# A fused two-layer transformer kernel: where the expert stage ends and the next layer norm begins

### What does this kernel compute?

```python
# layer 0, from its attention on
hidden = hidden + attn @ o_w.T
tok = rmsnorm(hidden, ffn_norm_w).reshape(T, D)
combine = ...                       # [T, 8], weights of the top 2 experts
eg = jnp.einsum('td,eid->eti', tok, wg)
eu = jnp.einsum('td,eid->eti', tok, wu)
eo = jnp.einsum('eti,edi->etd', silu(eg) * eu, wd)
layer0 = hidden + jnp.einsum('te,etd->td', combine, eo)
x = x + layer0
# layer 1
x1 = _ln(x) * (1.0 + scale1) + shift1
qkv = x1 @ qkv_w + qkv_b
...
```

### What was edited?

The last three slices of the expert stage, not the last two, are run half by half: units 16 to 18 are slices 8, 9, 10 for the first token half, units 19 to 21 the same for the second. The sum of x and the attention residual is made in units 4 to 7, between the two weighings of a unit, and after the stage only the expert sum is added. The first half's residual add and layer-norm statistics stand between the two weighings of units 20 and 21. GpSimd makes for these four tiles, besides the root, the product -mean x root, so that ScalarE can apply the norm as scale and bias (`apply1`). TensorE turns tiles 0 and 1 before the last unit's down product, and the number of dummy matmuls goes from 64 (14, 14, 6, 14, 16) to 26 (6, 20). ScalarE splits weight pieces 4 and 5 after the first unit of projections, not before. The buffers `z` and `mt` lie 2 D further on.

```diff
-               + [(m, c) for m in range(SS, MI - 2) for c in range(CHUNKS)]
-               + [(m, c) for c in range(CHUNKS) for m in range(MI - 2, MI)])
+               + [(m, c) for m in range(SS, MI - SS) for c in range(CHUNKS)]
+               + [(m, c) for c in range(CHUNKS) for m in range(MI - SS, MI)])
...
 # GpSimd
+            def rstd_ln(t):
+                pool.wait_ge(s_lnst, t + 1)
+                if t >= CT:
+                    inv_root(stat[:, 32 + t:33 + t], bst[:, t, 7:8], 1, 1.0, 1e-6, s_lrstd)
+                    return
+                r = stat[:, 32 + t:33 + t]
+                link(G.tensor_scalar(r, bst[:, t, 7:8], 1.0, 1e-6, ALU.mult, ALU.add))
+                link(G.tensor_tensor(r, r, half[:, 0:1], ALU.pow))
+                G.tensor_scalar(stat[:, t:t + 1], bst[:, t, 6:7], r, -1.0, ALU.mult, ALU.mult).then_inc(s_lrstd, 1)
+            for t in range(CT):
+                rstd_ln(t)
+            for t in range(CT):
+                mod_lo(t, t, mt[:, t % 2, :], s_xn1_ready)
...
 # ScalarE
+            def apply1(t):
+                act.wait_ge(s_lrstd, t + 1)
+                if t >= 2:
+                    act.wait_ge(s_zT, t - 1)
+                A(z[:, t % 2, :], xres[:, t, :], ACT.Identity, scale=stat[:, 32 + t:33 + t],
+                  bias=stat[:, t:t + 1]).then_inc(s_z_ready, 1)
+            apply1(0)
+            apply1(1)
             hidden_hi(NM - 1)
...
-            act.wait_ge(s_hm_used, NM)
-            for i in range(RAWS, WSLOTS):
-                piece_hi(NPROJ + i, i % RAWS, i)
-            for t in range(CT + 1):
-                if t < CT:
-                    take_x1(t)
-                if t >= 1:
-                    mod_hi(t - 1, t - 1, mt[:, (t - 1) % 2, :])
+            take_x1(0)
+            take_x1(1)
+            apply1(2)
+            mod_hi(0, 0, mt[:, 0, :])
+            apply1(3)
+            mod_hi(1, 1, mt[:, 1, :])
+            take_x1(2)
+            mod_hi(2, 2, mt[:, 0, :])
+            take_x1(3)
+            mod_hi(3, 3, mt[:, 1, :])
...
-            TAKEN = ((), (6, 7, 8), (9,), (10, 11, 12), (13, 14, 15), (16, 17), (18,), ())
+            TAKEN = ((4, 5), (6, 7, 8), (9,), (10, 11, 12), (13, 14, 15), (16, 17), (18,), ())
...
 # VectorE
             def residual1(a):
-                dve.wait_ge(s_hm_used, NM - CHUNKS * (CHUNKS - 1 - c))
+                dve.wait_ge(s_hm_used, (UNIT[MI - 1, 0] + 1, NM)[c])
+                dve.wait_ge(s_xh, a + 1)
                 t2 = slice(2 * a, 2 * a + 2)
-                link(V.tensor_tensor(hid[:, t2, :], ps[:, a, :].rearrange("p (b n) -> p b n", b=2), hid[:, t2, :], ALU.add))
-                V.tensor_tensor(xres[:, t2, :], xres[:, t2, :], hid[:, t2, :], ALU.add).then_inc(s_x1_ready, 1)
+                V.tensor_tensor(xres[:, t2, :], ps[:, a, :].rearrange("p (b n) -> p b n", b=2), xres[:, t2, :],
+                                ALU.add).then_inc(s_x1_ready, 1)
...
+                weigh_hi(n)
+                if 4 <= n < 4 + CT:
+                    if n == 4:
+                        dve.wait_ge(ld_xtok, 16)
+                    t2 = slice(2 * n - 8, 2 * n - 6)
+                    V.tensor_tensor(xres[:, t2, :], xres[:, t2, :], hid[:, t2, :], ALU.add).then_inc(s_xh, 1)
+                if n == NM - 2:
+                    residual1(0)
+                    ln1_stats(0)
+                    ln1_stats(1)
+                if n == NM - 1:
+                    residual1(1)
+                    ln1_stats(2)
+                weigh_lo(n)
+            ln1_stats(3)
+            for t in range(CT):
+                ln1_modulate(t)
+            for t in range(CT, TILES + 2):
...
 # TensorE, in the expert loop
                 if n >= 3:
                     moe_down(n - 2)
+                if n == NM:
+                    pe.wait_ge(s_hu_ready, NM)
+                    turn_z(0)
+                    turn_z(1)
...
-            pe.wait_ge(s_x1_ready, 1)
-            for t in range(CT):
-                keep_warm((14, 14, 6, 14)[t], 0)
-                turn_z(t)
-            keep_warm(16, 0)
             pe.wait_ge(s_x1_ready, 2)
+            turn_z(2)
+            keep_warm(6, 0)
+            turn_z(3)
+            keep_warm(20, 0)
             for u in range(U):
                 proj1(u)
```

More of the change, by code:

```diff
@@ L166, in build_program @@
         zx = work[:, 16 * BANK:16 * BANK + 6 * D]
-        z = zx[:, 0:2 * D].rearrange("p (r n) -> p r n", r=2)
-        mt = zx[:, 2 * D:4 * D].rearrange("p (r n) -> p r n", r=2)
+        z = zx[:, 2 * D:4 * D].rearrange("p (r n) -> p r n", r=2)
+        mt = zx[:, 4 * D:6 * D].rearrange("p (r n) -> p r n", r=2)
         mt2 = zx[:, 0:4 * D].rearrange("p (r n) -> p r n", r=4)
@@ L317, in build_program @@
         s_x1_ready = sem("x1_ready")
+        s_xh = sem("xh")
         s_z_ready = sem("z_ready")
@@ L605, in mod_lo @@
                                 f32(act_hi[:, :, t * P:(t + 1) * P]), ALU.subtract).then_inc(done_sem, 1)
[L607 to L613, removed]
+            def rstd_ln(t):
[12 more added lines that the diff above has]
+            for t in range(CT, TILES + 2):
+                if t < TILES:
+                    rstd_ln(t)
+                if t >= CT + 2:
+                    mod_lo(t - 2, t - 2, mt[:, t % 2, :], s_xn1_ready)
             for i in range(RAWS, NP1 - 1):
@@ L939, in _ @@
                 for i in TAKEN[u]:
-                    used_sem, count = piece_free(i)
+                    used_sem, count = piece_free(i) if i >= WSLOTS else (s_hm_used, NM)
                     act.wait_ge(used_sem, count)
@@ L1224, in _, with weigh_hi @@
             add_h(EARLY)
-            def weigh(n):
+            def weigh_hi(n):
                 m, c = MOE[n]
@@ L1237, in weigh, with weigh_lo @@
                                 ALU.mult).then_inc(s_hm32, 1)
+            def weigh_lo(n):
                 dve.wait_ge(s_hm_hi, n + 1)
@@ L1240, in weigh @@
                                 ALU.subtract).then_inc(s_hm_ready, 1)
[L1242 to L1256, removed]
+            def weigh(n):
+                weigh_hi(n)
+                weigh_lo(n)
             def residual1(a):
                 c = 2 * a // CT
-                dve.wait_ge(s_hm_used, NM - CHUNKS * (CHUNKS - 1 - c))
+                dve.wait_ge(s_hm_used, (UNIT[MI - 1, 0] + 1, NM)[c])
+                dve.wait_ge(s_xh, a + 1)
                 t2 = slice(2 * a, 2 * a + 2)
-                link(V.tensor_tensor(hid[:, t2, :], ps[:, a, :].rearrange("p (b n) -> p b n", b=2), hid[:, t2, :], ALU.add))
-                V.tensor_tensor(xres[:, t2, :], xres[:, t2, :], hid[:, t2, :], ALU.add).then_inc(s_x1_ready, 1)
+                V.tensor_tensor(xres[:, t2, :], ps[:, a, :].rearrange("p (b n) -> p b n", b=2), xres[:, t2, :],
+                                ALU.add).then_inc(s_x1_ready, 1)
             def ln_stats(src, t, done_sem):
@@ L1284, in modulate @@
                 V.tensor_tensor(m4, m4, over(ada[:, shift * DK:(shift + 1) * DK, b4], SEQ), ALU.add).then_inc(s_mod, 1)
[L1286 to L1301, removed]
@@ L1303, in _, with ln1_stats, ln1_modulate @@
-            ln1(range(0, CT))
-            ln1(range(CT, TILES))
+            def ln1_stats(t):
+                dve.wait_ge(s_x1_ready, t // 2 + 1)
+                ln_stats(xres[:, t, :], t, s_lnst)
+            def ln1_modulate(t):
+                dve.wait_ge(s_zT, t + 1)
+                modulate(ps[:, 4 + t % 2, 0:D], t, t, mt[:, t % 2, :], 2, 1, 0, s_xn1_ready)
+            for n in range(NM):
+                dve.wait_ge(s_sg_ready, n + 1)
+                dve.wait_ge(s_moe_u, n + 1)
+                if n >= 2:
+                    dve.wait_ge(s_hm32, n - 1)
+                V.tensor_tensor(hu[:, n % 2, :], sg[:, n % 2, :], ps[:, 5 + 2 * (n % 2), :], ALU.mult).then_inc(s_hu_ready, 1)
+                if n == 0:
+                    to_h2(EARLY)
+                if n == 1:
+                    route0(slice(EARLY, TILES), 2)
+                    weigh(0)
+                if n < 1:
+                    continue
+                weigh_hi(n)
+                if 4 <= n < 4 + CT:
[10 more added lines that the diff above has]
+                    ln1_stats(2)
+                weigh_lo(n)
@@ new lines, in _ @@
+            ln1_stats(3)
+            for t in range(CT):
+                ln1_modulate(t)
+            for t in range(CT, TILES + 2):
+                if t < TILES:
+                    if t % 2 == 0:
+                        residual1(t // 2)
+                    ln1_stats(t)
+                if CT + 1 <= t <= TILES:
+                    dve.wait_ge(s_lrstd, t)
+                    dve.wait_ge(s_zT, t - 2)
+                    ln_apply(z[:, (t - 1) % 2, :], xres[:, t - 1, :], t - 1, 32, s_z_ready)
+                if t >= CT + 2:
+                    ln1_modulate(t - 2)
@@ L1714, in moe_down, with turn_z @@
                 last.then_inc(s_hm_used, 1)
+            def turn_z(t):
+                pe.wait_ge(s_z_ready, t + 1)
+                if t >= 2:
```

(7 more changed lines are left out.)

### Where does the old version spend its time?

The page is one execution under the profiler, slowest core; times in us unless marked ns, Lnnn a source line. Parts: engine busy times, 40 slices in busy tenths (PEclk is TensorE's granted clock), DMA queues, the critical chain, the costliest instruction groups (busy, mean ns, idle before and its releaser), DMA issues.

```text
span 635.1 us, 13476 instructions
## 1 busy us (share of the span) xinstructions
PE 599.4 (94%) x5512; PEld 504.1 (79%) x5512; DVE 379.9 (60%) x672; ACT 342.4 (54%) x860; POOL 207.8 (33%) x218
## 2 busy tenths in 40 slices
PE   3688999999999999999999999999999999999997
PEld 1567888888888888888877888788788877788875
DVE  2589788778877566786674352442616276683553
ACT  2495688668775544453346454454444455655430
POOL 0566343444435503552135040112213016432000
PEclk9588999999999999999999999999999999999999
DMA  8551000000000138355001130103020001210023
GB/s 273 196 227 49 1 2 3 3 2 2 2 2 2 34 132 268 117 181 168 1 2 31 37 100 2 33 3 101 12 90 1 2 0 35 68 33 1 1 68 132
DMA packets 13676, 38.35 MB, mean 60 GB/s; under 512 B 2320, under 2 KB 3856, under 8 KB 13008
## 3 DMA queue, kind: packets, MB, share of 16 engines
q1 hardware_dynamic: 13376, 36.46, 17.7%
q10 hardware_dynamic: 240, 1.05, 0.6%
HBM read 36.39 MB, written 1.11 MB: 59 GB/s over the span
## 4 chain that ended last, share of the span: by engine, by line
PE 80%; DVE 9%; ACT 5%; DMA 2%; issue 2%; POOL 0%; SPq 0%; DVEq 0%; ACTq 0%
PE ps L1486 19%; PE ps L1487 18%; PE ps L1488 18%; PE ps L1604 8%; PE ps L1789 4%; PE ps L1563 2%; PE ps L1976 2%; DMA xT<-in_x_T 2%; ACT hid L684 2%; PE ps L1593 1%; PE ps L1581 1%; PE ps L1777 1%; DVE strm_lo L1318 1%; PE ps L1515 1%; ACT strm_hi L905 1%
## 5 line engine op out<-in xcount | busy, mean ns | idle before, releaser
L516 POOL TENSOR_TENSOR w_lo<-raw_w,w_hi 128x1024 fp32r<-128x1024 f32 x24 | 58.2, 2440 | 162.4 <-ACT w_hi L653 140.1
L1318 DVE SCALAR_TENSOR_TENSOR strm_lo<-ps,col,strm_hi 128x512 fp32r<-128x512 f32 x32 | 24.0, 751 | 103.9 <-ACT strm_hi L905 103.0
L1486 PE MATMUL ps<-w_hi,act_hi 128*128 128x512 f32 x160 | 65.9, 412 | 5.4 <-DVE act_lo L1070 2.7
L890 ACT ACTIVATE work<-ps,col 128x512 f32<-128x512 f32 x64 | 44.0, 689 | 44.9 <-PE ps L1488 44.8
L1486 PE MATMUL ps<-act_hi,w_hi 128*128 128x512 f32 x160 | 63.4, 396 | 2.0 <-ACT work L890 0.9
L1487 PE MATMUL ps<-w_lo,act_hi 128*128 128x512 f32 x160 | 63.5, 397 | 0.0
L1488 PE MATMUL ps<-w_hi,act_lo 128*128 128x512 f32 x160 | 63.4, 396 | 0.0
L1488 PE MATMUL ps<-act_hi,w_lo 128*128 128x512 f32 x160 | 62.4, 390 | 0.0
L1487 PE MATMUL ps<-act_lo,w_hi 128*128 128x512 f32 x160 | 62.3, 389 | 0.0
L1604 PE MATMUL ps<-raw_w,xT 128*128 128x256 f32 x256 | 61.3, 380 | 0.0
L1604 PEld LDWEIGHTS ps<-raw_w,xT 128*128 128x128 f32 x256 | 46.3, 190 | 5.3
(11 more groups left out here) (197 smaller groups left out, 1444.6 us busy)
## 6 DMA issues: line engine op xcount, KB each, us to landing
raw_w<-in_w_attn SPq DMA_DIRECT2D x20, 512.0 KB, 4.0
raw_s<-in_w_moe SPq DMA_DIRECT2D x11, 384.0 KB, 5.8
work<-comb_dram SPq DMA_DIRECT2D x21, 128.0 KB, 2.8
raw_w<-in_w_qkv SPq DMA_DIRECT2D x4, 512.0 KB, 12.4
raw_w<-in_w_o SPq DMA_DIRECT2D x1, 2048.0 KB, 8.2
work<-comb_dram SPq DMA_DIRECT2D x8, 256.0 KB, 4.8
raw_s<-in_w_ffn SPq DMA_DIRECT2D x8, 256.0 KB, 2.8
bd<-in_w_ada SPq DMA_DIRECT2D x1, 1536.0 KB, 6.4
```

The costliest lines, as they stand in the source:

```text
L516: G.tensor_tensor(flat(w_lo[:, slot]), raw, flat(f32(w_hi[:, slot])), ALU.subtract).then_inc(s_piece_lo, 1)
L890: A(dst[:, h * BANK:(h + 1) * BANK], src, ACT.Identity, bias=c_(b, 4 * j + h)).then_inc(s_q1_copied, 1)
L1318: V.scalar_tensor_tensor(flat(strm_lo[:, n % SS]), ps[:, 4 + n % 2, :], c_("bv", 4 * UNITS[u][0] + h), flat(f32(strm_hi[:, n % SS])), ALU. ...
L1486: mm(dst, ah, bh, start=start and i == 0, stop=False, **flags)
```

### How fast was the old version?

| what | value |
|---|---|
| time, median of 3 runs | 637.46 us |
| time of the profiled execution | 637.45 us |
| its span | 635.1 us |
| TensorE matmuls (PE) busy | 599.4 us, 94% |
| TensorE weight loads (PEld) | 504.1 us, 79% |
| VectorE (DVE) busy | 379.9 us, 60% |
| ScalarE (ACT) busy | 342.4 us, 54% |
| GpSimd (POOL) busy | 207.8 us, 33% |
| chain that ended last | PE 80%; DVE 9%; ACT 5%; DMA 2%; issue 2% |

### Did it help?

Run time went down by 1.0%.

| | before | after |
|---|---|---|
| time, median of 5 runs | 637.46 us | 632.30 us (630.95 to 633.37) |
| profiled execution: time | 637.45 us | 631.51 us |
| profiled execution: span | 635.1 us | 629.4 us |
| first projection matmul starts | 323.73 us | 318.15 us |

The ratio is 0.9896, with a 95% interval of 0.9872 to 0.9921. In a second session the changed kernel took 633.38 us (6 runs) beside 638.17 us for the kernel before (23 runs), a ratio of 0.9912 [0.9889, 0.9935]. By the medians the gain is 5.2 and 4.8 us, by the ratios 6.6 and 5.6 us.

A forecast was written before the change was run, and what follows sets the result against it. TensorE bounds the expert stage and projections, a VectorE, GpSimd and ScalarE chain the gap between; starting that chain two units earlier moves the first projection from 323.73 to 318.2, 5.5 us, mid-stage adds free: 632.0 us, range 630.6 to 634.4.

The forecast's parts named there:

- TensorE is the limit in the expert stage and not between it and the projections: Expert stage: TensorE busy 84.00 of 84.40 us; from there to the first projection, 11.2 us filled with dummy matmuls and transposes.
- the way to 640 us: Expert stage: roots hold ScalarE's tile 1, slices starve on routing weights or slice 10; 4 us there, 4 at its end.
- Add and statistics fit into VectorE's wait in unit 20, and overrun it by 0.7 us in unit 21: Last expert units: add (0.70) and two tiles' statistics (about 0.6 each) fit 2.16 us idle; unit 21's low part 0.7 late.
- The first projection starts at 318.2: After the expert stage: modulations and splits of tiles 2 and 3 give 318.2, 5.5 us earlier than 323.73.
- the sum: After the last down product (near 313.3): two turns (1.0), 26 dummies (2.9) and a 0.6 gap give 317.8.
- the power at 0.57 us: GpSimd's roots: 0.57 us for one power, about 1.2 us a tile with three linked steps.
- The four adds in mid-stage are free: Mid expert stage: adds of 0.7 us each priced at nothing, as VectorE is busy for 56.24 of 84.40 us.
- Nothing should be given back: Behind the first projection: no loss, as weight pieces 4 and 5 are wanted only two projection units later.
- The other half of the argument: Second token half: its norm starts as early before its turns as in the kernel before, so no loss.

### Why was the prediction right, and the one step that failed?

**The outcome.** 632.0 us was predicted and 632.3 measured; how close that is owes something to luck, since a loss of 1.4 us and a gain of about 1.6 us behind the first projection were not foreseen (below). The main cause is that the chain from the residual add over statistics, root, norm, turn, modulation and split, for which TensorE waited with dummy matmuls, starts while TensorE still works on the last two expert units. From a mark on ScalarE ahead of both (the rounding of unit 20) to the first projection it was 16.84 us before and 11.21 after, 5.6 us less. With only the start put back behind the last unit it was 14.62 us and the kernel took 636.84 us, against 633.38 for the changed kernel in the same session. So 3.4 us come from the early start. The other 2.2 come from the rest of the change together (x and the attention residual added in mid-stage, the norm on ScalarE, the other order of slices and turns), which was not taken apart; the chain holds one add of 0.7 us there and four in the kernel before.

**TensorE is the limit in the expert stage and not between it and the projections.** Right. The kernel before with 26 dummies for 64, 4.4 us of matmuls less, took 638.70 us against 638.17 (ratio 1.0003 [0.9982, 1.0024]). Its first projection came 0.9 us later from the mark, not 4.4 us earlier, and that is the firmer sign, for the equal time hides three unequal parts: in its profile 0.9 us are lost there and 1.5 us to a late fall of the clock, and 2.0 us are won where it lacks the pauses told of below. The other order of slices, feared as the way to 640 us, starved nothing: from 233 to 305.2 us no wait of TensorE shows in either trace.

**Add and statistics fit into VectorE's wait in unit 20, and overrun it by 0.7 us in unit 21.** Right: idle time ahead of unit 20's low part went from 2.16 to 0.35 us, and the low part of unit 21 started at 310.93 and not at 310.27. The two turns put there to fill TensorE's time ran from 310.48 to 311.51, and the last down product began at 311.68.

**The first projection starts at 318.2.** It started at 318.15. The last down product ended at 313.38, where 313.3 was forecast. The terms behind it were not quite those of the sum: the 26 dummies end at 317.53 (317.2 by the sum, without its gap), and what releases the projection is the chain of data. That chain runs through GpSimd, which takes the roots of all four tiles before the first low part. A tile is three linked instructions: 1.24 us for tile 3, as forecast (1.2), but 1.71 us for tile 2. VectorE waits 1.04 us for the low part of tile 0 before it can write the modulation of tile 2. I had the power at 0.57 us, but not that order as the limit. The 1.71 us hold something that I had overlooked: the first instruction for tile 2 took 0.70 us in both profiles of the changed kernel and 0.19 with the chain put back behind the last unit. In the changed kernel it runs beside VectorE's last low part (310.97 to 311.67 and 310.93 to 311.62), with the chain put back it does not. So half a microsecond of the chain lies there; whether the one instruction held up the other was not tested.

**The norm on ScalarE.** One application with scale and bias per partition takes 0.60 us there (about 0.4 on VectorE before). The Trainium skill, "ScalarE: Activation LUTs", section "What ACT_TABLE_LOAD costs", gives 280 ns + 0.833 ns an element with one pointer operand and 93 ns for each further one; an estimate from these figures for 256 elements and two such operands is 586 ns. The trace agrees with its 0.60 us. The second application, the one that the way to 640 us named, put off the rounding of unit 21 from 309.60 to 310.28; that rounding ends at 310.89, just when VectorE is through with the statistics of tile 2, so neither engine alone made the low part late.

**The four adds in mid-stage are free.** Right: over the 26 us that hold them VectorE has 2.4 us more work, and TensorE is busy for 26.00 of 26.00 us in both kernels.

**"Nothing should be given back."** This is the step that failed. I argued that weight pieces 4 and 5 are wanted only two projection units later, so that rounding them after unit 0 costs nothing. They are wanted late, but the engine that rounds them is wanted at once: 1.99 us of rounding stood before ScalarE's first take of unit 1, and with two PSUM banks TensorE waited 1.41 us. The gap between the first two score reductions of VectorE, one in each projection unit, is 21.7 us with the pieces there and 20.32 with them ahead of unit 0. By the traces this takes 1.4 of the 5.6 us back. The other half of the argument held: the first tile of the second half is turned 5.7 us behind the first projection in both kernels.

**A gain that was not forecast.** From the mark to the end of the profile it is 328.2 us before, and 322.5 and 322.2 in the two profiles of the changed kernel, 5.7 and 6.0 us less. Of these, 5.6 are there at the first projection, and 1.2 are lost up to the second score reduction (21.7 us from the first against 20.54). But from the second to the eighth it is 167.98 and 167.95 us, against 169.57 in the kernel before: 1.6 us are won where the program is the same. They are pauses of 0.3 to 0.4 us inside groups of small matmuls, which the profile of the kernel before has in five of its eight groups, from the second to the sixth, and the changed kernel in none of these. I had taken this to be no part of the change. But all five profiles of programs with fewer dummies ahead of the stage lie between 167.93 and 167.98 us, so it may well come with the change, by how many instructions stand ahead (last section). No experiment tested it.

**What stays open.** The medians say 5.2 and 4.8 us (637.46 to 632.30, 638.17 to 633.38), the intervals of the ratios 4.1 to 8.2 us. This fits 5.7 and 6.0, and would fit the 4.2 that are left without the pauses too. Nor does the version with the weight pieces put back prove itself by its medians: 632.86 us against 633.38, with overlapping intervals. Its executions had a lower granted clock, 0.975 in the mean against 0.979. Over the 55 executions of that session the time rises by about 0.29 us for each 0.001 that the clock is lower; at equal clock the version would be 1.6 us faster, give or take 1.0. This is an estimate, and it supposes that the lower clock is not the version's own doing, which no run shows.

### What carries over to other kernels?

When the matrix engine waits for a chain of small steps between two stages, look for idle slots of the other engines inside the last units of the stage before, and order that stage so that half of its result is complete when those slots come; dummy matmuls in the gap are no measure of what can be won, the chain is. When work is moved off a busy spot, ask not only when its result is wanted but what the engine that does it must do next: 2 us of unurgent work ahead of a PSUM eviction cost 1.4 us. Count milestones from a mark just ahead of the change, since identical early stages differed here by 3.2 us between executions, more than half of the effect. And compare the stages behind the change as well, even where their code is the same: 1.6 us appeared there that the change had not aimed at.

### What did the runs show of the hardware that I had not expected?

**A pause inside a group of small matmuls.** The 128 score matmuls between two projection units (128x32 each) took 1.60 to 1.66 us in four of eight places in the profile of the kernel before, and 1.30 in three:

```profile
417.68 1.62 PE L1777 MATMUL ps<-work 128*32 128x32 f32 x128
```

The same group, in the kernel before with 26 dummies for 64, took:

```profile
421.00 1.30 PE L1777 MATMUL ps<-work 128*32 128x32 f32 x128
```

The clock was granted in full in both. The matmuls themselves are not slower: each lasts 196 ns (median), and they start 7 ns apart in the slow group as in the fast one, but in the group at 417.68 nothing starts for 0.35 us behind the 120th. The fifth slow place, at 474.18, has such a pause behind the 114th. The changed kernel pauses in its first group, in one of two profiles, and in its eighth, in both, ahead of the last two matmuls:

```profile
336.62 1.65 PE L1827 MATMUL ps<-work 128*32 128x32 f32 x128
```

The traces show a partner of the pause: a packet of 16 KB of the DMA queue of kind "instruction". In all 11 groups of the six profiles that pause by over 0.2 us, such a packet had started 0.5 to 1.4 us before the group, and the pause ended 2.4 to 2.7 us after that start; of the 37 other groups 4 have a packet there. In the kernel before it comes 1.3 us ahead of each of the five slow groups; with 38 dummies fewer it comes 1.0 to 1.7 us behind the start of each of them. In the two profiles of the changed kernel the packets stand in the same places within 0.5 us. So it looks as if the matmuls waited for their instructions, and as if the number of instructions ahead decides where; no experiment tested either.

**A lower clock behind two short gaps.** In the kernel before with 26 dummies TensorE had gaps of 1.76 and 1.58 us with only one tile's turn (about 0.6 us) between them, and the granted clock went from 1.00 (2.4 GHz) to 0.50 (1.2 GHz) for some 6 us (from the stretch of 318 to 320, at 0.66, to that of 324 to 326, at 0.64). The same kernel with 64 dummies kept 1.00 there. At the lower clock two turns on the chain put it 0.45 us later each, so in this pair of profiles the dummies earned 0.9 us, though they were not the limit; the median times, 638.70 and 638.17 us, do not show it by themselves. The changed kernel has work in place of most of the dummies and also keeps 1.00.

**A fall of the clock late in the kernel, in some executions.** Behind the routing products of the last stage (16 matmuls of only 8 columns in about 2 us) the clock fell to one half for about 3 us in three of six profiles: in the one with pieces 4 and 5 early, in the one with 26 dummies and in the one with the chain late, not in those of the kernel before and of the changed kernel, taken twice. With the pieces early:

```profile
599.89 1.95 PE L1870 MATMUL ps<-r_w,xT 128*128 128x8 f32 x16 [0.31 <-DVE xT L1386]
...
603.73 0.63 PE L1536 MATMUL ps<-act_lo,strm_hi 128*128 128x512 f32 x1
...
606.80 0.40 PE L1536 MATMUL ps<-act_lo,strm_hi 128*128 128x512 f32 x1
```

A matmul starts every 0.43 us there and not every 0.23. Such a profile is at least 1.5 us longer from the last score reduction to the end (103.0 to 103.4 against 101.4 to 101.5 us), as much as the experiment with the weight pieces was to measure. The code of this stage is the same in all six, and the routing products take 1.95 us in all six, so they alone do not decide it.
